# VectorE's small steps kept out of GpSimd's split in the second attention, and the maxima's remainder kept in PSUM

**Trace summary.** The page is one execution under the profiler, slowest core; times in us unless marked ns, Lnnn a source line. Parts: engine busy times, 40 slices in busy tenths (PEclk is TensorE's granted clock), DMA queues, the critical chain, the costliest instruction groups (busy, mean ns, idle before and its releaser), DMA issues.

```text
span 1575.3 us, 31231 instructions
## 1 busy us (share of the span) xinstructions
PE 1241.0 (79%) x8928; PEld 697.9 (44%) x8929; DVE 1122.1 (71%) x3220; ACT 858.4 (54%) x1940; POOL 505.0 (32%) x465
## 2 busy tenths in 40 slices
PE   2498897898888649887787778687878798729996
PEld 1244454454454349887222323232323232229996
DVE  5666876867867346886887878688888778445675
ACT  0055554554555417776275757466666666605774
POOL 3200322223122235754322242424241401133554
PEclk9899998999999769999799999898999999959999
DMA  3232112022020213223113021212111110022343
GB/s 117 100 123 78 49 61 88 22 78 92 27 77 16 82 42 81 84 65 112 55 66 91 17 91 30 83 40 61 60 56 52 55 53 15 8 90 67 101 123 99
DMA packets 96272, 106.73 MB, mean 68 GB/s; under 512 B 15192, under 2 KB 82016, under 8 KB 95949
## 3 DMA queue, kind: packets, MB, share of 16 engines
q1 hardware_dynamic: 85112, 82.53, 17.2%
q0 software_dynamic: 8704, 17.06, 3.3%
q10 hardware_dynamic: 2304, 5.28, 1.0%
HBM read 57.27 MB, written 48.07 MB: 67 GB/s over the span
## 4 chain that ended last, share of the span: by engine, by line
PE 50%; DVE 20%; issue 10%; ACT 9%; DMA 5%; SPq 3%; POOL 2%; ACTq 0%; DVEq 0%; POOLq 0%
PE ps L1549 8%; PE ps L1730 8%; PE ps L1533 7%; PE ps L1743 7%; PE ps L1515 7%; DVE negmax L1292 6%; ACT shared L772 4%; PE ps L1575 2%; DMA stacks<-maxparts 2%; PE ps L1636 2%; SPq L520 1%; PE ps L1518 1%; DVE xn L972 1%; ACT oT L780 1%; PE ps L1536 1%
## 5 line engine op out<-in xcount | busy, mean ns | idle before, releaser
L772 ACT ACTIVATE shared<-ps 128x512 f32<-128x512 f32 (+3 forms) x1024 | 500.9, 519 | 432.6 <-PE ps L1533 216.4
L1292 DVE TENSOR_REDUCE negmax<-ps 128x1 f32<-128x512 f32 (+3 forms) x864 | 549.6, 664 | 200.5 <-PE ps L1518 115.4
L1533 PE MATMUL ps<-stacks 128*128 128x512 bf16 (+3 forms) x1024 | 355.8, 359 | 87.7 <-ACT shared L772 58.8
L1515 PE MATMUL ps<-stacks 128*128 128x512 bf16 (+3 forms) x1024 | 343.9, 361 | 86.9 <-DVE negmax L1292 60.3
L1549 PE MATMUL ps<-shared,vones 128*16 128x512 f32 (+3 forms) x2048 | 241.1, 544 | 4.8 <-ACT oT L780 1.3
L1515 PEld LDWEIGHTS ps<-stacks 128*128 128x128 bf16 x1024 | 102.4, 101 | 291.1 <-DVE negmax L1292 199.9
L1533 PEld LDWEIGHTS ps<-stacks 128*128 128x128 bf16 x1024 | 101.2, 99 | 258.1 <-ACT shared L772 192.8
L680 POOL DMA_INDIRECT expert_lists<-rec_out,slots x128 | 124.5, 973 | 243.6 <-DVE rec_out L1258 208.6
L729 POOL DMA_INDIRECT expert_rows<-shared,row_ids x144 | 144.2, 1001 | 159.2 <-DVE shared L1432 134.9
L632 POOL TENSOR_TENSOR rstd<-var_eps,neghalf 128x4 f32<-128x4 f32 x32 | 33.0, 1034 | 291.1 <-DVE var_eps L969 281.5
L1536 PE MATMUL ps<-cbf 128*128 128x128 bf16 x512 | 109.3, 223 | 0.0
(11 more groups left out here) (205 smaller groups left out, 1800.2 us busy)
## 6 DMA issues: line engine op xcount, KB each, us to landing
part_blocks<-parts SPq DMA_DIRECT2D x96, 144.0 KB
stacks<-part_blocks SPq DMA_DIRECT2D x64, 216.0 KB
part_blocks<-parts SPq DMA_DIRECT2D x96, 128.0 KB
stacks<-part_blocks SPq DMA_DIRECT2D x64, 192.0 KB
shared<-expert_lists SPq DMA_DIRECT2D x144, 66.0 KB, 1.9
shared<-in_wstream ACTq DMA_DIRECT2D x16, 322.0 KB, 5.6
ystage<-expert_rows SPq DMA_DIRECT2D x16, 256.0 KB
stacks<-expert_rows SPq DMA_DIRECT2D x16, 256.0 KB
```

Of the source, the lines that this page charges most:

```text
L772: nc.scalar.activation(probs[:, quad % 4, h, 0:w], ps[:, SBANKS + i % EBANKS, 0:w], ACT.Exp, scale=SCALE).then_inc(s["exp_done"], 1)
L1292: nc.vector.tensor_reduce(negmax[:, half, :].rearrange("p (g t q) -> p g t q", g=2, q=NT)[:, g, h0:h0 + nh, q], ps[:, i % SBANKS, 0:nh * w ...
L1515: mm = nc.tensor.matmul(ps[:, i % SBANKS, o:o + w], qstacks[odd][:, first_tile(g) + h, q * P:(q + 1) * P], kstacks[odd][:, first_head(g) + ...
L1533: mm = nc.tensor.matmul(st[:, 0:S - q0], kstacks[odd][:, first_head(g) + h, kt * P:(kt + 1) * P], qstacks[odd][:, first_tile(g) + h, q0:S] ...
```

**Starting point.**

| | before |
|---|---|
| median of 3 runs | 1574.54 us (1572.74 to 1581.19) |
| the profiled execution, its own time | 1577.17 us |
| its span in the profile | 1575.3 us |
| mean granted TensorE clock, share of full speed | 0.924 |
| TensorE matmul busy | 1241.0 us (79%) |
| VectorE busy | 1122.1 us (71%) |
| ScalarE busy | 858.4 us (54%) |
| GpSimd busy | 505.0 us (32%) |

**Task.**

```python
x = x + attn_a(layernorm(x))            # 16 heads of 8, rotary, causal softmax
x = x + moe(layernorm(x))               # top 2 of 8 experts
x = x + attn_b(layernorm(x))
x = x + moe(layernorm(x))

def attn_b(h):
    h_tan = log_map0(h, c)                                  # arcsinh(n)/n * h
    q, k, v = (heads(h_tan @ w.T + b) for w, b in (q_, k_, v_))
    q_hyp, k_hyp = exp_map0(q, c), exp_map0(k, c)           # sinh(n)/n * q
    q_time = sqrt(1 / c + sum(q_hyp * q_hyp))               # k_time likewise
    logits = -(q_hyp @ k_hyp.T - q_time * k_time.T) / sqrt(8)
    return merge(softmax(logits) @ v) @ wo.T + bo           # 512 x 512 per head, no mask

def moe(x):
    probs = softmax(x @ router.T)
    top_w, top_idx = top_k(probs, 2)                        # weights divided by their sum + 1e-9
    return sum(top_w * (relu(x @ w1[e].T + b1[e]) @ w2[e].T + b2[e]))
```

**Modification.**

`hypT0` to `hypT3` go from 1.12 to 1.48 to places 1.20 to 1.64, so that the split starts later in the second half; the steps of the routing, of the normalisation and of the maps go earlier or closer together. At place 1.68 VectorE takes all small steps that are left up to the next name ("quiet"), and from there to place 0.08 of the next batch it takes none beside the maxima ("resume"). In the first attention "quiet" stands at the end of the batch and "resume" at its start. In both attentions the remainder of the maxima's parts is kept in the PSUM bank beside the transposed maxima, in place of an SBUF tile, and the bank is released (`max_done`) after the last of the four operations, in place of the second.

```diff
--- before.py
+++ after.py
@@ -48,7 +48,7 @@
 LAYERS = 2
 EPS = 1e-5
 MASKED = -1e30
-DVE_STEPS = {"a": (0, 42, 2, 8), "b": (8, 43, 2, 22)}
+DVE_STEPS = {"a": (0, 42, 3, 8), "b": (8, 43, 3, 22)}
 PIECES = {"a": (1, 1, 1, 1), "b": (2, 1, 1, 1)}
 POOL_STEPS = 10
 FFN_STEPS = 14
@@ -90,11 +90,12 @@
           "vproj": 0.24, "normT": 0.38, "proj0": 0.60, "proj1": 0.88, "proj2": 1.12, "proj3": 1.28, "rstd": 1.50,
           "vcopy1": 0.16, "vcopy0": 1.16},
     "b": {"oT0": 0.20, "oT1": 0.31, "oT2": 0.42, "oT3": 0.53, "onormT": 0.66, "oproj": 0.78, "rstd2": 1.02,
-          "norm2T": 1.17, "rec": 1.19, "logits": 1.30, "rexp": 1.56, "rank": 1.70,
-          "vproj": 0.23, "normT": 0.33, "proj0": 0.42, "proj1": 0.52,
-          "square": 0.60, "root": 0.74, "sinh": 0.92, "hypT0": 1.12, "hypT1": 1.24, "hypT2": 1.36, "hypT3": 1.48,
-          "rows": 0.98, "rstd": 1.20, "nc": 1.40, "ln": 1.56,
+          "norm2T": 1.16, "rec": 1.18, "logits": 1.28, "rexp": 1.50, "rank": 1.60,
+          "vproj": 0.23, "normT": 0.33, "proj0": 0.44, "proj1": 0.55,
+          "square": 0.64, "root": 0.78, "sinh": 0.96, "hypT0": 1.20, "hypT1": 1.36, "hypT2": 1.50, "hypT3": 1.64,
+          "rows": 0.90, "rstd": 1.10, "nc": 1.28, "ln": 1.42,
           "vcopy1": 0.16, "vcopy0": 1.16}}
+QUIET = {"a": (2.0, -1.0), "b": (1.68, 0.08)}
 ACT_FIRST = ("rec", "rexp", "ln", "square", "root", "sinh", "vcopy0", "vcopy1")
 LAG = {"pe": 0.0, "act": 0.015, "dve": 0.03}
 
@@ -124,7 +125,7 @@
     return list(end * (at[:-1] + at[1:]) / (2 * at[-1]))
 
 
-def order(ph, eng, e, s, at, end=SCORES_END):
+def timed(ph, eng, e, s, at, end=SCORES_END):
 
 
     exps = [S + P - (kt * P if ph == "a" else 0) for _ in range(2) for kt in range(NT) for _ in range(4)]
@@ -136,7 +137,17 @@
             items.append((p, ("ahead", name)))
         lag = 0.0 if eng == "act" and name in ACT_FIRST else LAG[eng]
         items.append((min(p + lag, 1.0), ("side", name)))
-    return [item for _, item in sorted(items, key=lambda it: it[0])]
+    return sorted(items, key=lambda it: it[0])
+
+
+def order(*args):
+
+    return [item for _, item in timed(*args)]
+
+
+def places_of(*args):
+
+    return [p for p, _ in timed(*args)]
 
 
 def batch_order(ph, eng, half, prev, following):
@@ -144,7 +155,12 @@
     names = ["vcopy1"] + (POST if prev else []) + (["vproj", "vcopy0"] if following >= 1 else [])
     names += (PREP[ph] + PREP_END[ph] if following >= 2 else []) + (NORM[ph] if following >= 3 else [])
     at = [(PLACE[ph][name] - half, name) for name in names if half <= PLACE[ph][name] < half + 1]
-    return order(ph, eng, True, following >= 1 or not half, at)
+    items = order(ph, eng, True, following >= 1 or not half, at)
+    if eng == "dve":
+        place = QUIET[ph][0] - 1 if half else QUIET[ph][1]
+        n = sum(p < place for p in places_of(ph, eng, True, following >= 1 or not half, at))
+        items.insert(n, ("quiet" if half else "resume", None))
+    return items
 
 
 def prologue_order(ph, eng):
@@ -230,7 +246,6 @@
         vstage = sb("vstage", [P, NT, D])
         vones = sb("vones", [P, NT, H, 16])
         negmax = sb("negmax", [P, 2, 2 * 4 * NT])
-        maxrest = sb("maxrest", [32, P])
         maxparts = sb("maxparts", [32, 2, 3, P], BF16)
         shared = sb("shared", [P, 2 * 4 * 2 * S])
         probs = shared[:].rearrange("p (a h n) -> p a h n", a=4, h=4)
@@ -1296,21 +1311,27 @@
                     return
                 chain = chains[ph][2]
                 chain.round(2 * b + half)
-                m = ps[0:32, i % SBANKS, 0:P]
+                m, maxrest = ps[0:32, i % SBANKS, 0:P], ps[0:32, i % SBANKS, P:2 * P]
                 chain.link(nc.vector.tensor_copy(maxparts[:, half, 0, :], m))
-                nc.vector.tensor_tensor(maxrest[:], m, maxparts[:, half, 0, :], ALU.subtract).then_inc(s["max_done"], 1)
-                dve.wait_ge(s["max_done"], base + i + 2)
-                chain.link(nc.vector.tensor_copy(maxparts[:, half, 1, :], maxrest[:]))
-                nc.vector.tensor_tensor(maxparts[:, half, 2, :], maxrest[:], maxparts[:, half, 1, :],
-                                        ALU.subtract).then_inc(s["maxparts_ready"], 1)
+                chain.link(nc.vector.tensor_tensor(maxrest, m, maxparts[:, half, 0, :], ALU.subtract))
+                chain.link(nc.vector.tensor_copy(maxparts[:, half, 1, :], maxrest))
+                ins = nc.vector.tensor_tensor(maxparts[:, half, 2, :], maxrest, maxparts[:, half, 1, :], ALU.subtract)
+                ins.then_inc(s["maxparts_ready"], 1)
+                dve.wait_ge(s["maxparts_ready"], 2 * b + half + 1)
+                dve.sem_inc(s["max_done"], 1)
                 chain.end()
 
-            def part(ph, b, half, sequence, flows):
+            def part(ph, b, half, sequence, flows, steps=True):
 
                 for kind, i in sequence:
+                    if kind == "quiet":
+                        for flow in flows:
+                            flow.some(1000)
+                    if kind in ("quiet", "resume"):
+                        steps = kind == "resume"
                     if kind == "s":
                         maximum(ph, b, half, i)
-                        for flow, n in zip(flows, PIECES[ph]):
+                        for flow, n in zip(flows, PIECES[ph] if steps else ()):
                             flow.some(n)
                     owner = 0 if i in POST else 2 if i == "vproj" else 3 if i in NORM[ph] else 1
                     if kind == "ahead":
@@ -1324,7 +1345,7 @@
                          Pieces(*([add_v_bias(b + 1)] if following >= 1 and ph == "b" else [])),
                          Pieces(*([norm(ph, b + 3)] if following >= 3 else []))]
                 for half in range(2):
-                    part(ph, b + half, 1 - half, batch_order(ph, "dve", half, prev, following), flows)
+                    part(ph, b + half, 1 - half, batch_order(ph, "dve", half, prev, following), flows, half == 1)
                 for flow in flows:
                     flow.finish()
```

**Effect.** Change in run time: -1.0%.

The kernel after takes 1560.86 us (median of 4 runs, 1557.18 to 1563.98), the kernel before 1577.49 us beside it: a ratio of 0.9895, 95% interval 0.9875 to 0.9915, so it is faster by 0.85 to 1.25%.

What follows compares the result with a forecast made beforehand. It took VectorE to set the pace in second halves of second-attention batches, losing time to GpSimd's split. From 1574.5 us it took 22 us off and added 3 us for the remainder in PSUM: 1555 us, between 1540 and 1573.

Steps and rivals of the forecast that it cites:

- three tiny operations lose 5.5 us a batch to the split: Second half of a second-attention batch: VectorE's SBUF operations of 1.37, 1.16 and 3.55 us wait some 5.5 us for GpSimd.
- maxima, which read PSUM, do not: Second attention: VectorE's maxima read PSUM and are not held by GpSimd's split, so only they should stand beside it.
- the term of 4.5 us won in a batch, 22 us in five: Second halves of five second-attention batches: 4.5 us won in each, 22 us in all, of 27 us at most.
- a tail bound by TensorE and ScalarE: Last stretch of the half: TensorE and ScalarE will bind it after the change, so not all 5.5 us return.
- steps that must fit ahead: Steps from the last stretch must fit ahead of place 1.68, where TensorE is nearly full, so not all returns.
- the way that the forecast named for a slower end: Flush at 1.68 waits the full 4 us; nothing won, about 1584 us; slower by over 0.5% had chance 0.08.
- denser steps that delay the scores by 2 us: Ahead of the flush at 1.68: denser steps delay the scores by another 2 us a batch, part of the slower case.
- The term "five batches": Second attention: five batches have both routing and a split, giving 5 x 5.5 = 27 us at most.
- The term of 3 us for the remainder in PSUM in 32 halves: Maxima whose remainder goes through PSUM: some 3 us given back over 32 halves.
- the bank's later release: PSUM bank released later: should hide behind the DMAs of the maxima's rows.

**Why the prediction was right in direction, and how two errors brought its size close.**

The main cause of the 16.6 us: VectorE's small operations with two inputs in SBUF, and its casts and copies under a predicate between SBUF tiles, wait until the running operation of GpSimd's split ends. In the kernel before, such waits came to 33.8 us in the second attention; with the split cut to 128 of its 2048 columns and nothing else changed, the kernel fell by as much, from 1578.4 to 1544.6 us (31 to 39 us by the interval). The change moves the split behind most of these operations and leaves 18.7 us of waiting, 15.1 us less.

- The forecast said that three tiny operations lose 5.5 us a batch to the split, and that maxima, which read PSUM, do not. That held: moved ahead of the split, the three took 0.15 to 0.18 us, and six maxima in a row under the split took 3.68 us. But reading PSUM is not needed for that: in the kernel before, a reciprocal and two reductions that read one SBUF tile each took 0.15 to 0.18 us under the split too. The operations that waited have two SBUF inputs, or are casts or copies under a predicate: an addition with two inputs of 128x4 in SBUF took 3.55 us and ended 0.02 us behind GpSimd's operation. The Trainium skill, "SBUF — State Buffer", section "Who interferes with whom", has VectorE and GpSimd share a pair of SBUF ports, taken for a whole instruction by the one that issues first, wanted by operations with two SBUF inputs and by copies and casts in a two-port mode; the trace agrees for the addition. A cast of 128x4 elements was held as well, for 3.90 us until 0.02 us behind the end of GpSimd's operation; in which mode it ran no run shows.
- The step that failed is the term of 4.5 us won in a batch, 22 us in five: batches 1 to 4 won 2.1 to 2.4 us and batch 5 3.1, 12.1 us in all. The forecast left 1 us a batch for a tail bound by TensorE and ScalarE and for steps that must fit ahead. What came is a new wait: the last cast of the routing starts 0.18 us behind the split and is held for 3.90 us, TensorE idles for 4.05 us and then runs for a while at the lower of its two clock levels (0.63 in place of 0.39 us a matmul, the granted clock 0.77 in the mean). Before, the last of the three waits made it idle for 4.87 us at this place, with 0.63 us a matmul behind it, so that most of this loss stayed. The tail has room: with the last transpose ahead of the split put 0.08 of a half later, so that no cast met the split, these halves were 3.9 to 5.1 us shorter still, and the kernel took 1534.4 us.
- This wait is the first part of the way that the forecast named for a slower end ("an operation of it waits the full 4 us again"). Its second part, denser steps that delay the scores by 2 us, did not come: one wait of 3.7 us took the place of three that made 5.6, and the difference of 1.9 us is most of the 2.1 to 2.4 that a batch won.
- The term "five batches" was too small. Batch 0 has a split and no routing, but steps of the normalisation met the split there, and its second half went from 39.83 to 32.98 us, 6.9 us that the sum lacked. The timeline of VectorE in the kernel before shows them:

```profile
831.41 1.28 DVE L1033 TENSOR_TENSOR lm<-lm 128x4 f32<-128x4 f32 x1
...
833.22 1.53 DVE L1037 COPY_PREDICATED lm<-lm_small,lm 128x4 f32<-128x4 int32 x1
...
835.27 3.62 DVE L1040 TENSOR_TENSOR lm<-lm,rstd 128x4 f32<-128x4 f32 x1
```

- So 22 us were forecast from five halves, and 19.0 us came from six, 12.1 from those five and 6.9 from the sixth. Two errors nearly cancel: that the size came out close is luck.
- The term of 3 us for the remainder in PSUM in 32 halves was near the mark as a cost: quiet halves of the first attention got 0.07 to 0.08 us longer, which would be some 2.4 us over 32 (an estimate, as the halves of the second attention vary too much to show it). It missed what the remainder in PSUM is worth in the second attention: with the remainder in SBUF again, two operations of the maxima waited for the split in batch 0, and the next half took 44.7 in place of 37.8 us. That the bank's later release is free was right in the first attention, where quiet halves with that release and the remainder in SBUF took 28.22 us, as before.
- The stretch at the end of a batch in which VectorE takes no small steps does nothing measurable: without it the kernel took 1557.75 us against 1560.86, with overlapping intervals. The places of the steps and of the transposes ahead of the split carry the gain, and no run separates these two.

**What to carry to other kernels.**

Look for operations that are far longer than others of their form, and lay their ends beside the ends of the other engine's: an end in common is worth more than a busy share. Where one engine holds up another, the price is set by the longest operation that can be met and not by the one that waits (a cast of 0.16 us took 3.90), so count each meeting, batch by batch, the first and last batches too. When work is moved out of the way, check that the last of it clears with room to spare: here 0.2 us too late in each of five batches left 18.7 us of waiting.

**What was unexpected of the hardware.**

One of two inputs in PSUM is enough to keep a small operation from waiting. A subtraction of 32x128 elements with one input in PSUM took 0.28 to 0.29 us under the split, under GpSimd's cast and under its subtractions alike; with both inputs in SBUF it took 4.17 us under a subtraction of GpSimd's, in place of 0.28. A cast to bf16 took 0.28 us from PSUM and 1.60 us from SBUF (0.21 when nothing holds it), both under GpSimd's cast. The Trainium skill, "SBUF — State Buffer", says in the section "Who interferes with whom" that an operation with at most one SBUF input, outside the two-port modes, doesn't meet GpSimd; the trace agrees, with reductions and a reciprocal of one SBUF tile (0.15 to 0.18 us under the split) too. The copy under a predicate did wait (1.53 us in place of 0.16). GpSimd did not pay: the two subtractions of its split took 4.05 to 4.10 us whether something waited for them or not.
